# Attention and mixture-of-experts layer on eight cores: where weight-cast pieces are dealt, when chunk 0's weights load, and expert weight loads in halves

## The chip, the cores and the metric

The kernel runs on all eight cores of one Trainium2 chip. Each core computes one half of one of four sequences; the cores do not exchange data. Times are device microseconds of the slowest core; a profiled execution shows what every engine and DMA queue of that core did.

## The reference

Input X is 4 sequences of 2048 tokens with 2048 features. Two residual layers follow each other, each with a layer norm ahead of it.

```
n = layernorm(x)
q, k, v = split(n @ W_in.T + b_in)         # rotary on the first half of q's and k's features
A = sum over tokens (k / |k| * v)          # one row per sequence
x = x + n + ((A * q) @ W_out.T + b_out)
n = layernorm(x)
top2 = the two experts of eight with the largest n @ gate_w.T, weights by softmax
x = x + n_2 where n_2 = sum over top2 of weight * (n @ expert_w[e] + expert_b[e])
```

## The kernel before, in words

Five engines run hand-ordered programs: TensorE (PE), ScalarE (ACT), VectorE (DVE), GpSimd (POOL) and SyncE (SP). Semaphores order them. DMAs are issued from three of them, each with a queue of its own in the trace: POOL (q0, the only one that can change the type on the way, f32 to bf16), SP (q1) and ACT (q10).

**Attention.** PE makes K and V for all 2048 tokens and Q for the core's own 1024, by weight tiles of 128 output features (`wr`, a ring of ten buffers). There are 48 tiles with a sequence number `seq`: 0 to 15 for K, 16 to 31 for V, 32 to 47 for Q. In V a tile is used for four groups of 16 matmuls, in Q for two. POOL issues the load of tile `seq` when PE has finished tile `seq - 10` (L995 and L1002); the load turns f32 into bf16.

**Pieces.** In the same loop (L1007 to L1010) POOL issues `piece()`, a DMA from DRAM to DRAM that turns one half row block of an expert's weights from f32 (`e_w`) to bf16 (`e_wb`), 832 KB as written. 32 pieces, two for each of 16 pairs (chunk c, expert e) in the list `CAST`, are dealt: one a tile for `seq` 18 to 41, and a second one for the even `seq` up to 32. The W_out parts (`wo`, 2 MB as written) are issued from the same queue at `seq` 29, 33, 37 and 41 (L1014).

**Out projection.** After the last Q group, SP loads four x tiles and the bias row block `bo` (L1117 to L1123), 1 MB each, POOL issues four chunk-0 weight loads (L1022), and PE does 8 token tiles of four groups (L322). DVE adds x, ACT and DVE do the second layer norm, PE transposes it (L334) and makes the logits. The next x tiles follow when the stores of the tile four back have landed.

**Routing.** DVE sorts the 2048 (token, expert) assignments of the core into 23 slots of 128 rows by expert; a slot has one expert only. POOL gathers each slot's rows (`xg`, L1049).

**Expert stage.** The output features are cut into five chunks of 416 (the last 384) columns. Loop: chunk c outer, slot j inner. PE does 16 matmuls and a bias matmul for a slot, ACT scales the result into one of four staging buffers `stg` (L596), POOL scatters it to DRAM (`yd`, L1067), and ACT may use a staging buffer again when its scatter has landed. In chunk 0 each slot also has 16 transposes of a later slot, and a gather eight slots ahead. Weights of all eight experts lie in a ring of eight buffers, one per expert. Chunk c+1's weights are loaded during chunk c, from `e_wb` where a pair is in `CAST`, else from `e_w` in f32. An indirect load takes row numbers computed from the routing: experts 0 to 5 are loaded at slots `EARLY` if their slots are over by then, and a second, late load at the slots `LATE` skips what has been loaded; experts 6 and 7 load at slots 21 and 22. SP, beside it, reads `yd` back, adds x through DVE and writes the output.

Before, the f32 loads in the stage are: none for chunk 1, experts 4 to 7 for chunk 2, all for chunks 3 and 4. Chunk 0: experts 0 to 3 by POOL in f32, 4 to 7 by ACT from `e_wb` (L599 to L602).

Of the kernel before, what the change touches and what calls it, by code (L numbers as in the profile page):

```python
# [6 lines left out]
F32 = mybir.dt.float32  # L7
BF16 = mybir.dt.bfloat16
U32 = mybir.dt.uint32
# [13 lines left out]
ND = 16  # L23
# [15 lines left out]
CAST = [(0, e) for e in range(4, NE)] + [(1, e) for e in range(NE)] + [(2, e) for e in range(4)]  # L39
# [11 lines left out]
def buf(e):  # L51
    return (e + 4) % 8
# [6 lines left out]
class Program:  # L59
# [8 lines left out]
    def declare(self):  # L68
# [68 lines left out]
        def pack(o, end, items):  # L137
# [32 lines left out]
            ("early", [128, NE], F32), ("wrow", [128, NE], F32), ("skip", [128, 2, NE], F32), ("ends", [128, NE], F32),  # L170
# [4 lines left out]
            ("wid", [128, 2, NE], U32), ("gs", [128, NS], F32), ("eh", [128, NS], BF16),  # L175
# [6 lines left out]
        self.e_wb = [nc.dram_tensor(f"e_wb{c}", [n, 128, ND * WC[c]], BF16).ap() for c, n in enumerate((4, NE, 4))]  # L182
# [36 lines left out]
    def S(self, n):  # L219
        return self.small["s_" + n]  # L220
# [7 lines left out]
    def landed(self, c, e):  # L228

        return 16 * (5 + (1 if e < 4 else 0) + c * (2 if e < len(EARLY) else 1))  # L230
# [226 lines left out]
    def act(self, s):  # L457
# [157 lines left out]
    def dve(self, v):  # L615
# [14 lines left out]
        for e in range(NE):  # L630
            v.memset(sm["early"][:, e:e + 1], float(EARLY[e] + 1 if e < len(EARLY) else 0))
        v.tensor_scalar(out=sm["wrow"][:, :], in0=sm["iota_e"][:, :], scalar1=128.0, scalar2=sm["iota_p"][:, 0:1],
                        op0=ALU.mult, op1=ALU.add)
        v.memset(sm["eps"][:, :], LN_EPS)
# [261 lines left out]
        for k in range(2):  # L896
            o = v.scalar_tensor_tensor(out=sm["wid"][:, k, :], in0=sm["skip"][:, k, :], scalar=4096.0,
                                       in1=sm["wrow"][:, :], op0=ALU.mult, op1=ALU.add)
# [62 lines left out]
    def pool(self, g):  # L961
# [22 lines left out]
        def piece():  # L984
            c, e, h = left.pop(0)
            n = ND * WC[c] // 2
            g.dma_start(out=self.e_wb[c][e - 4 * (c == 0), :, h * n:(h + 1) * n],
                        in_=self.e_w[c][e, :, h * n:(h + 1) * n]).then_inc(self.d_pc[e], 16)
# [30 lines left out]
        lim_w = g.to_reg(NE * 128 - 1)  # L1019

        def load0(e):
            g.dma_start(out=self.wbuf(buf(e), 0), in_=self.e_w[0][e]).then_inc(self.d_w[buf(e)], 16)  # L1022

        def load(c, e, late):

            if (c, e) in CAST:
                src = self.e_wb[c]
                g.wait_ge(self.d_pc[e], 32 * (c + 1) if e >= 4 else 32 * c)
# [12 lines left out]
        assert not left  # L1041
# [21 lines left out]
        for c in range(NC):  # L1063
            for j in range(NS):
# [147 lines left out]
def _lay_out(W_in, b_in, W_out, b_out, gate_w, expert_w, expert_b):  # L1212
# [23 lines left out]
    def table(f):  # L1236
# [9 lines left out]
        **{f"e_w{c}": np.stack([by_width(expert_w[e], c) for e in range(NE)]) for c in range(NC)},  # L1246
# [25 lines left out]
```

## Time and profile before

| | |
|---|---|
| Median of three runs | 1343.14 us (1340.65 to 1350.64) |
| Profiled execution | 1338.49 us, span of its slowest core 1336.9 us |
| Spans of the eight cores | 1316.3 to 1336.9 us |
| PE busy | 1133.2 us, 85% of the span |
| DVE, ACT, POOL busy | 397.2, 306.1, 253.4 us |
| DMA queue q0 (POOL) | 150.06 MB, 64.9% of 16 engines' span |
| DMA queues q1 (SP), q10 (ACT) | 78.68 MB, 18.1%; 6.82 MB, 1.6% |

All times are of core 0, counted from its first instruction. The bytes of a DMA are those written. A DMA's "us to landing" runs from its issue to its semaphore, so it holds the time in which it stood behind others in its queue.

### The profile page before, as it was taken

What the parts mean: (1) busy time and instruction counts of PE and PEld (TensorE: products, weight loads), DVE (VectorE), ACT (ScalarE), POOL (GpSimd) and SP (SyncE); (2) the same over time, 40 slices, a digit from 0 to 9 for tenths busy, and PEclk for the clock granted to TensorE, in tenths of its full rate; (3) what the DMA queues carried; (4) which work ended last, traced back from release to release, by engine and by line L of the source; (5) the groups of instructions that cost most, each with busy time, mean ns of one, the idle gap of its engine ahead of it and who ended that gap; (6) DMA issues with size and microseconds to landing.
All of it is one profiled execution on the core that took longest, in us unless ns stands there. A gap on an engine that the chain in (4) does not pass through costs nothing.

```text
span 1336.9 us, 17592 instructions; the slowest of 8 cores (1316.3 to 1336.9 us)
## 1 busy us (share of the span) xinstructions
PE 1133.2 (85%) x5963; PEld 549.9 (41%) x5963; DVE 397.2 (30%) x853; ACT 306.1 (23%) x361; POOL 253.4 (19%) x300
## 2 busy tenths in 40 slices
PE   1899999999999999999489936999987876785793
PEld 1444444444444444444144424555433332332351
DVE  4466223336544444400346651110000000000022
ACT  4566335430000001222043322332110111111120
POOL 2000001001001000000000004555443234132341
PEclk9999999999999999999789977999988887888896
DMA  8954479999999999973994258997989998999866
GB/s 226 244 161 158 66 107 117 119 123 160 122 141 119 140 126 142 130 126 83 209 259 158 95 200 274 297 244 267 312 178 191 203 219 157 202 205 220 170 206 209
DMA packets 58449, 236.68 MB, mean 177 GB/s; under 512 B 11927, under 2 KB 22327, under 8 KB 49536
## 3 DMA queue, kind: packets, MB, share of 16 engines
q0 software_dynamic: 31712, 150.06, 64.9%
q1 hardware_dynamic: 26080, 78.68, 18.1%
q10 hardware_dynamic: 576, 6.82, 1.6%
q8 instruction: 56, 0.92, 0.3%
q14 instruction: 25, 0.20, 0.1%
HBM read 361.65 MB, written 72.35 MB: 325 GB/s over the span
## 4 chain that ended last, share of the span: by engine, by line
PE 58%; DMA 27%; DVE 4%; issue 4%; ACT 3%; DVEq 2%; POOL 1%; another core or an unknown queue 1%; SPq 0%; ACTq 0%; POOLq 0%
PE ps L274 40%; DMA yd<-stg,dst 13%; PE ps L431 10%; DMA ring<-e_w,wid 6%; PE ps L322 4%; DMA x<-x_all 3%; DMA xs<-x_all 3%; PE ptr L401 1%; PE ps L434 1%; DVE bn L762 1%; DMA xg<-x2d,idx 1%; DVEq L769 1%; POOL yd L1067 1%; POOL ring L1033 1%
## 5 line engine op out<-in xcount | busy, mean ns | idle before, releaser
L274 PE MATMUL ps<-xlnT,wr 128*128 128x512 bf16 x2560 | 559.8, 381 | 9.7 <-ACT xlnT L478 8.4
L431 PE MATMUL ps<-ring,xg 128*128 x1840 | 373.4, 360 | 76.6 <-DMA ring<-e_w,wid 40.3
L274 PEld LDWEIGHTS ps<-xlnT,wr 128*128 128x128 bf16 x2560 | 250.9, 98 | 313.7 <-issue 18.2
L431 PEld LDWEIGHTS ps<-ring,xg 128*128 128x128 bf16 x1840 | 182.9, 103 | 238.4 <-issue 130.2
L1067 POOL DMA_INDIRECT yd<-stg,dst x115 | 119.7, 1041 | 260.6 <-ACT stg L596 236.8
L596 ACT ACTIVATE stg<-ps,gs 128x416 f32<-128x416 f32 (+1 forms) x115 | 67.8, 602 | 409.0 <-DMA yd<-stg,dst 281.2
L946 DVE TENSOR_TENSOR xc<-xc,y 128x832 f32<-128x832 f32 x16 | 16.4, 1027 | 359.8 <-DMA y<-yd 359.8
L322 PE MATMUL ps<-wo,yT 128*128 128x512 bf16 x512 | 118.3, 389 | 5.6 <-DVE x L755 4.2
L701 DVE SCALAR_TENSOR_TENSOR pb<-ps,bcol,kT 128x512 bf16<-128x512 f32 x64 | 47.9, 750 | 110.6 <-PE ps L274 110.6
L322 PEld LDWEIGHTS ps<-wo,yT 128*128 128x128 bf16 x512 | 49.9, 100 | 65.5 <-issue 12.3
L486 ACT ACTIVATE kT<-ps,bcol 128x512 bf16<-128x512 f32 x64 | 43.9, 685 | 123.2 <-PE ps L274 123.2
L545 ACT ACTIVATE qs<-ps,bcol 128x512 bf16<-128x512 f32 x16 | 10.9, 687 | 251.7 <-PE ps L274 251.7
L1049 POOL DMA_INDIRECT xg<-x2d,idx x23 | 22.5, 980 | 181.3 <-issue 180.7
L693 DVE TENSOR_TENSOR acc<-acc,sq 128x2048 f32<-128x2048 f32 x15 | 34.4, 2292 | 66.4 <-ACT sq L516 65.7
L261 PE MATMUL ptr<-ident,xln 128*128 128x128 bf16 x256 | 20.1, 242 | 31.7 <-ACT xln L465 31.7
L715 DVE SCALAR_TENSOR_TENSOR junk<-pb,acc 128x512 bf16<-128x512 bf16 x64 | 44.3, 693 | 6.2
L642 DVE BATCH_NORM_STATS2 bn<-xs 128x6 f32<-128x512 f32 x64 | 39.6, 681 | 21.6 <-DMA xs<-x_all 20.6
L1002 POOL DMA_DIRECT2D wr<-w_v x16 | 8.7, 542 | 185.5 <-PE ps L274 185.5
L1033 POOL DMA_INDIRECT ring<-e_w,wid x34 | 36.6, 1078 | 37.7 <-DMA ring<-e_w,wid 28.3
L749 DVE TENSOR_TENSOR x<-x,bo 128x2048 f32<-128x2048 f32 x8 | 18.0, 2245 | 79.0 <-DMA bo<-b_o 72.2
L401 PE MATMUL ptr<-ident,xg 128*128 128x128 bf16 x368 | 26.1, 227 | 17.1 <-DMA xg<-x2d,idx 15.2
L926 DVE COPY xg<-ptr 128x1024 bf16<-128x1024 bf16 x23 | 15.9, 692 | 82.5 <-PE ptr L401 60.7
(152 smaller groups left out, 591.8 us busy)
## 6 DMA issues: line engine op xcount, KB each, us to landing
e_wb<-e_w POOLq DMA_DIRECT2D x32, 832.0 KB, 33.4
xs<-x_all SPq DMA_DIRECT2D x16, 1024.0 KB, 10.7
y<-yd SPq DMA_DIRECT2D x32, 416.0 KB
wr<-w_k POOLq DMA_DIRECT2D x16, 512.0 KB, 26.6
wr<-w_v POOLq DMA_DIRECT2D x16, 512.0 KB, 10.6
wo<-w_o POOLq DMA_DIRECT2D x4, 2048.0 KB, 62.9
wr<-w_q POOLq DMA_DIRECT2D x16, 512.0 KB, 53.1
x<-x_all SPq DMA_DIRECT2D x8, 1024.0 KB, 6.4
```

The lines of the kernel that those rows point to most:

```text
L274: mm = te.matmul(ps[:, :], self.wr[seq % NR][:, dc, :], xh[:, dc, lo:lo + CH], start=(dc == 0), stop=(dc == ND - 1))
L322: mm = te.matmul(ps[:, :], self.yT[:, dc, t * 128:(t + 1) * 128], self.wo[q][:, dc, :], start=(dc == 0), stop=(dc == ND - 1))
L401: tr = te.transpose(self.ps_tr(b)[:, i * 128:(i + 1) * 128], self.xg[j][:, dc * 128:(dc + 1) * 128], sm["ident"][:, :])
L431: te.matmul(ps[:, 0:W], self.xg[j][:, dc * 128:(dc + 1) * 128], self.ring[:, bass.ds(v - self.RB, W * 2)].bitcast(BF16), start=(dc == 0), ...
L486: s.activation(out=self.kT[:, o, c * CH:(c + 1) * CH], in_=self.ps[G % NB][:, :], func=AF.Identity, bias=sm["bcol"][:, o:o + 1]).then_inc( ...
L596: s.activation(out=self.stg[n % NSTG][:, 0:WC[c]], in_=self.ps[G % NB][:, 0:WC[c]], func=AF.Identity, scale=sm["gs"][:, j:j + 1]).then_inc ...
L642: v.bn_stats(out=sm["bn6"][:, 6 * c:6 * c + 6], in_=xs[:, c * 512:(c + 1) * 512])
L693: v.tensor_add(out=self.acc[:, :], in0=self.acc[:, :], in1=self.sq[n % 2][:, :]).then_inc(S("add"), 1)
L701: v.scalar_tensor_tensor(out=self.pb[n % NPB][:, :], in0=self.ps[G % NB][:, :], scalar=sm["bcol"][:, 16 + o:17 + o], in1=self.kT[:, o, c * ...
L715: v.scalar_tensor_tensor(out=self.junk[:, :], in0=self.pb[n % NPB][:, :], scalar=1.0, in1=self.acc[:, c * CH:(c + 1) * CH], op0=ALU.mult, ...
L1033: g.indirect_dma_start(out=self.wbuf(buf(e), c), out_offset=None, in_=src.rearrange("e p f -> (e p) f"), in_offset=bass.IndirectOffsetOnAx ...
L1067: g.indirect_dma_start(out=self.yd[c], out_offset=bass.IndirectOffsetOnAxis(ap=sm["dst"][:, j:j + 1], axis=0), in_=self.stg[n % NSTG][:, 0 ...
```

## The change

The list of pairs to cast becomes 22 pairs (44 pieces) over all five chunks; for each chunk the experts from `CAST_FROM[c]` up. So the f32 loads in the expert stage are experts 0 to 5 for chunk 1, 0 to 2 for chunks 2 and 3, 0 and 1 for chunk 4. POOL issues two pieces a tile for `seq` 18 to 25, then one, with a second at even `seq` 26 to 32, on to `seq` 47, and the last two after the chunk-0 loads. Experts stand in reverse order in `e_w`, so that one row number serves both sources.

POOL waits for the first four x tiles before its four chunk-0 loads. ACT issues experts 4 and 5 where it issued all four, and 6 and 7 behind the first slot's copy.

Each indirect weight load becomes two of half a row; of an early load the second half is issued one slot later. The row numbers `wid` have four variants instead of two.

```diff
-CAST = [(0, e) for e in range(4, NE)] + [(1, e) for e in range(NE)] + [(2, e) for e in range(4)]
+CAST_FROM = [4, 6, 3, 3, 2]
+CAST = [(c, e) for c in range(NC) for e in range(CAST_FROM[c], NE)]
...
-        for e in range(4, NE):
+        def load0(e):
             s.wait_ge(self.d_pc[e], 32)
-            s.dma_start(out=self.wbuf(buf(e), 0), in_=self.e_wb[0][e - 4]).then_inc(self.d_first[e], 16)
+            s.dma_start(out=self.wbuf(buf(e), 0), in_=self.e_wb[0][NE - 1 - e]).then_inc(self.d_first[e], 16)
+        load0(4)
+        load0(5)
         s.wait_ge(S("dif"), 1)
...
         untranspose3(0)
+        load0(6)
+        load0(7)
         untranspose3(1)
...
-            if 18 <= seq < 42:
+            if 18 <= seq:
                 piece()
-            if 18 <= seq < 34 and seq % 2 == 0:
+            if 18 <= seq < 26 or 26 <= seq < 34 and seq % 2 == 0:
                 piece()
...
-            if late and e < len(EARLY):
-                g.wait_ge(self.d_w[buf(e)], self.landed(c, e) - 16)
-            g.indirect_dma_start(out=self.wbuf(buf(e), c), out_offset=None, in_=src.rearrange("e p f -> (e p) f"),
-                                 in_offset=bass.IndirectOffsetOnAxis(ap=sm["wid"][:, late, e:e + 1], axis=0),
+            if late and h == 0 and e < len(EARLY):
+                g.wait_ge(self.d_w[buf(e)], self.landed(c, e) - 32)
+            n = ND * WC[c] // 2
+            g.indirect_dma_start(out=self.wbuf(buf(e), c)[:, h * n:(h + 1) * n], out_offset=None,
+                                 in_=src.rearrange("e p (h f) -> (e p h) f", h=2),
+                                 in_offset=bass.IndirectOffsetOnAxis(ap=sm["wid"][:, 2 * late + h, e:e + 1], axis=0),
...
         g.wait_ge(S("qr"), 8)
+        for i in range(4):
+            g.wait_ge(self.d_xi[i], 16)
         for e in range(4):
             load0(e)
-        assert not left
+        while left:
+            piece()
...
                     if j in EARLY:
-                        load(c + 1, EARLY.index(j), 0)
+                        load(c + 1, EARLY.index(j), 0, 0)
+                    if j - 1 in EARLY:
+                        load(c + 1, EARLY.index(j - 1), 0, 1)
                     if j in LATE:
-                        load(c + 1, LATE.index(j), 1)
+                        load(c + 1, LATE.index(j), 1, 0)
+                        load(c + 1, LATE.index(j), 1, 1)
```

## Rows read from the trace of the kernel before

**Rows 1.** The page, DMA engines' busy tenths in 40 slices of 33.4 us

```profile
DMA  8954479999999999973994258997989998999866
```

**Rows 2.** Timeline of POOL, 400 to 520 us: start, us, instruction, count

```profile
401.82 0.54 POOL L1014 DMA_DIRECT2D wo<-w_o  x1
...
511.77 0.53 POOL L987 DMA_DIRECT2D e_wb<-e_w  x1
512.44 0.53 POOL L1014 DMA_DIRECT2D wo<-w_o  x1
518.15 0.53 POOL L1002 DMA_DIRECT2D wr<-w_q  x1 [5.18 <-PE ps L274]
```

**Rows 3.** DMA issues at 401, 511, 512 and 518 us: KB, us to landing

```profile
wo<-w_o POOLq DMA_DIRECT2D x1, 2048.0 KB, 62.2
...
wo<-w_o POOLq DMA_DIRECT2D x1, 2048.0 KB, 64.9
e_wb<-e_w POOLq DMA_DIRECT2D x1, 832.0 KB, 53.0
...
wr<-w_q POOLq DMA_DIRECT2D x1, 512.0 KB, 62.6
```

**Rows 4.** PE's DMA wait from 500 us, the chain in Q, a window's busy times

```profile
PE ps L274 <- DMA wr<-w_q: 1.2, 1, 1.2
...
581.00 41.61 PE ps L274 x192
...
594.00:622.00 28.00, 28.00 (x131) 12.68 (x130) 0.00 (x0) 6.22 (x8) 0.00 (x0) 1.00 0.01 3
```

**Rows 5.** Chain of waits, out projection (start, us); a window (last: clock, DMA, GB/s)

```profile
624.04 43.31 DMA x<-x_all
...
671.66 1.86 PE ptr L334 x16
...
690.96 0.89 PE ptr L334 x16
...
707.64 0.89 PE ptr L334 x16
...
625.00:630.00 5.00, 5.00 (x25) 2.25 (x24) 0.00 (x0) 2.09 (x1) 0.50 (x1) 1.00 1.10 320
```

**Rows 6.** Chain of waits, the first gather after routing

```profile
800.10 12.95 DMA xg<-x2d,idx
```

**Rows 7.** Chunks 0 to 4: us, PE, PEld, DVE, ACT, POOL busy, clock, DMA, GB/s

```profile
817.30:912.70 95.40, 93.50 (x746) 55.42 (x744) 15.73 (x25) 33.10 (x44) 48.43 (x49) 1.00 0.86 253
912.70:999.00 86.30, 79.97 (x426) 39.43 (x425) 7.72 (x8) 13.86 (x23) 38.84 (x38) 0.98 0.96 268
999.00:1120.80 121.80, 89.13 (x394) 41.23 (x393) 8.33 (x9) 13.53 (x24) 40.42 (x39) 0.82 0.97 197
1120.80:1238.20 117.40, 88.66 (x392) 40.94 (x391) 8.11 (x9) 13.32 (x24) 38.93 (x39) 0.83 0.97 197
1238.20:1314.10 75.90, 67.31 (x355) 34.62 (x353) 8.74 (x9) 13.15 (x23) 27.50 (x27) 0.92 0.77 195
```

**Rows 8.** DMA queues in chunks 2, 4 and 1: packets, MB, share

```profile
q0 software_dynamic: 3520, 17.06, 79.2%
q1 hardware_dynamic: 2816, 6.82, 17.2%
...
q0 software_dynamic: 1926, 6.30, 38.8%
...
q0 software_dynamic: 3376, 17.05, 73.5%
```

**Rows 9.** Chain of waits, two successive slots of chunk 1

```profile
909.37 2.92 PE ps L431 x16
912.57 2.92 PE ps L431 x16
```

**Rows 10.** Timeline of POOL, an indirect weight load and its gap

```profile
1064.01 1.05 POOL L1033 DMA_INDIRECT ring<-e_w,wid  x1 [0.30 <-ACT stg L596]
```

More of the change, by code:

```diff
@@ L169, in declare @@
             ("gsum", [128, NS], F32), ("low", [128, 2 * NE, NE], F32), ("cmp", [128, NS, NE], F32),
-            ("early", [128, NE], F32), ("wrow", [128, NE], F32), ("skip", [128, 2, NE], F32), ("ends", [128, NE], F32),
+            ("early", [128, NE], F32), ("wrow", [128, 2, NE], F32), ("skip", [128, 2, NE], F32), ("ends", [128, NE], F32),
         ])
@@ L174, in declare @@
             ("ident", [128, 128], BF16), ("idx", [128, NS], U32), ("dst", [128, NS], U32), ("tab", [128, 24], I32),
-            ("wid", [128, 2, NE], U32), ("gs", [128, NS], F32), ("eh", [128, NS], BF16),
+            ("wid", [128, 4, NE], U32), ("gs", [128, NS], F32), ("eh", [128, NS], BF16),
         ])
@@ L181, in declare @@
         self.yd = [nc.dram_tensor(f"yd{c}", [2 * TO, WC[c]], F32).ap() for c in range(NC)]
-        self.e_wb = [nc.dram_tensor(f"e_wb{c}", [n, 128, ND * WC[c]], BF16).ap() for c, n in enumerate((4, NE, 4))]
+        self.e_wb = [nc.dram_tensor(f"e_wb{c}", [n, 128, ND * WC[c]], BF16).ap() for c, n in enumerate(NE - a for a in CAST_FROM)]
         self.ps = [nc.alloc_psum_tensor(f"ps{i}", [128, 512], F32) for i in range(NB)]
@@ L228, in landed @@
     def landed(self, c, e):
-        return 16 * (5 + (1 if e < 4 else 0) + c * (2 if e < len(EARLY) else 1))
+        return 16 * (5 + (1 if e < 4 else 0) + 2 * c * (2 if e < len(EARLY) else 1))
     def bank_free(self, te, G):
@@ L631, in dve @@
             v.memset(sm["early"][:, e:e + 1], float(EARLY[e] + 1 if e < len(EARLY) else 0))
-        v.tensor_scalar(out=sm["wrow"][:, :], in0=sm["iota_e"][:, :], scalar1=128.0, scalar2=sm["iota_p"][:, 0:1],
+        v.tensor_scalar(out=sm["wrow"][:, 0, :], in0=sm["iota_e"][:, :], scalar1=-128.0, scalar2=sm["iota_p"][:, 0:1],
                         op0=ALU.mult, op1=ALU.add)
+        v.drain()
+        v.tensor_scalar(out=sm["wrow"][:, 1, :], in0=sm["wrow"][:, 0, :], scalar1=2.0,
+                        scalar2=256.0 * (NE - 1) + 1.0, op0=ALU.mult, op1=ALU.add)
+        v.drain()
+        v.tensor_scalar(out=sm["wrow"][:, 0, :], in0=sm["wrow"][:, 1, :], scalar1=-1.0, scalar2=None, op0=ALU.add)
         v.memset(sm["eps"][:, :], LN_EPS)
@@ L896, in dve @@
         for k in range(2):
-            o = v.scalar_tensor_tensor(out=sm["wid"][:, k, :], in0=sm["skip"][:, k, :], scalar=4096.0,
-                                       in1=sm["wrow"][:, :], op0=ALU.mult, op1=ALU.add)
+            for h in range(2):
+                o = v.scalar_tensor_tensor(out=sm["wid"][:, 2 * k + h, :], in0=sm["skip"][:, k, :], scalar=4096.0,
+                                           in1=sm["wrow"][:, h, :], op0=ALU.mult, op1=ALU.add)
         o.then_inc(S("wid"), 1)
@@ L986, in piece @@
             n = ND * WC[c] // 2
-            g.dma_start(out=self.e_wb[c][e - 4 * (c == 0), :, h * n:(h + 1) * n],
-                        in_=self.e_w[c][e, :, h * n:(h + 1) * n]).then_inc(self.d_pc[e], 16)
+            g.dma_start(out=self.e_wb[c][NE - 1 - e, :, h * n:(h + 1) * n],
+                        in_=self.e_w[c][NE - 1 - e, :, h * n:(h + 1) * n]).then_inc(self.d_pc[e], 16)
         for seq in range(48):
@@ L1017, in pool, with load @@
         lim_y = g.to_reg(2 * TO - 1)
-        lim_w = g.to_reg(NE * 128 - 1)
+        lim_w = g.to_reg(NE * 256 - 1)
         def load0(e):
-            g.dma_start(out=self.wbuf(buf(e), 0), in_=self.e_w[0][e]).then_inc(self.d_w[buf(e)], 16)
-        def load(c, e, late):
+            g.dma_start(out=self.wbuf(buf(e), 0), in_=self.e_w[0][NE - 1 - e]).then_inc(self.d_w[buf(e)], 16)
+        def load(c, e, late, h):
             if (c, e) in CAST:
                 src = self.e_wb[c]
-                g.wait_ge(self.d_pc[e], 32 * (c + 1) if e >= 4 else 32 * c)
+                g.wait_ge(self.d_pc[e], 32 * sum((i, e) in CAST for i in range(c + 1)))
             else:
                 src = self.e_w[c]
-            if late and e < len(EARLY):
-                g.wait_ge(self.d_w[buf(e)], self.landed(c, e) - 16)
-            g.indirect_dma_start(out=self.wbuf(buf(e), c), out_offset=None, in_=src.rearrange("e p f -> (e p) f"),
-                                 in_offset=bass.IndirectOffsetOnAxis(ap=sm["wid"][:, late, e:e + 1], axis=0),
+            if late and h == 0 and e < len(EARLY):
[4 more added lines that the diff above has]
+                                 in_offset=bass.IndirectOffsetOnAxis(ap=sm["wid"][:, 2 * late + h, e:e + 1], axis=0),
                                  bounds_check=lim_w, oob_is_err=False).then_inc(self.d_w[buf(e)], 16)
@@ L1245, in _lay_out @@
         g_w=np.ascontiguousarray(gate_w.T.reshape(ND, 128, NE).transpose(1, 0, 2).reshape(128, ND * NE)),
-        **{f"e_w{c}": np.stack([by_width(expert_w[e], c) for e in range(NE)]) for c in range(NC)},
+        **{f"e_w{c}": np.stack([by_width(expert_w[NE - 1 - e], c) for e in range(NE)]) for c in range(NC)},
         e_b=np.ascontiguousarray(expert_b)), table(np.cos), table(np.sin)
```

## The prediction

> **What bounds the kernel now.** First the page's row of DMA activity by slices [rows 1]: from slice 5 to slice 17 the 16 DMA engines are nine tenths busy or more, then come an idle hole, and then, from slice 23 to the end, a second full stretch. So I read the queue of GpSimd (POOL) in time order. In the V and Q stages PE never lacks data but once: the Q tile of sequence number 42, issued at 518.15 us and landed 62.6 us later, came at 580.8 and cost PE a wait of 1.2 us [rows 2, 3, 4]. That queue has no slack left at that point. It is empty again from 594 us to the end of the Q stage at 622.6 [rows 4], after which POOL issues the four chunk-0 loads. The out projection then stands still for x tiles that land beside those loads [rows 5]. After routing, PE waits 13 us for the first gather [rows 6]. In the expert stage the five chunks take 95, 86, 122, 117 and 76 us [rows 7]; chunks 2 and 3, during which eight f32 loads land, have the DMA engines 97% busy and PE 73 and 76%. A slot at full clock takes 3.2 us [rows 9], so 23 slots need 74 us. DMA time is what the change shifts about.
>
> **Price of a piece.** The queue works in order, so landings give service times. The w_o part issued at 401.82 landed at 464.0, the piece issued at 511.77 at 564.8, the next w_o part at 577.3, the next Q tile at 580.8 [rows 2, 3]. A w_o part (2048 KB) therefore takes 12.5 us and a 512 KB tile 3.2. Between 464.0 and 564.8 lie eight tiles, eight pieces and one w_o part: (100.8 - 12.5 - 8 x 3.2) / 8 = **7.8 us a piece**; for the 384-wide chunk 7.8 x 384/416 = 7.2.
>
> **1. Twelve more pieces.** Two a tile instead of 1.5 in sequence 18 to 25 makes four more ahead of tile 42; 34 to 41 keep one each; 42 to 47 get one each (six more); two come after the chunk-0 loads. The queue was busy throughout [rows 1], so nothing absorbs them: tile 42 lands 4 x 7.8 = 31 us later, less 2 because some pieces ahead are now 384 wide, so at 610. Each tile after it follows a piece, 7.2 + 3.2 = 10.4 us: tile 47 lands at 662. PE takes 6.9 us for a tile (192 matmuls in 41.6 us are six [rows 4]) and is ready earlier every time, so the Q stage ends at 669 instead of 622.6. With 2 us for a clock that falls in the gaps (0.82 is granted in the gapped chunk 2 [rows 7]): **+48 us**. Bounds: +30 if the extra pieces cost what a tile does by byte (832/512 x 3.2 = 5.2 us), +54 at 8.5 us a piece.
>
> **2. Chunk-0 loads after the x tiles.** Now POOL waits for four x tiles before its loads. Behind that wait on POOL stand only these loads, two pieces and gathers that are due 130 us later. The transposes of token tiles 0 and 1 start 49 and 68 us after the Q stage [rows 5], because x0, the bias row block, x1 and x2 (4 MB) needed until 667.4, some 94 GB/s, while the stretch before the loads got under way ran at 320 [rows 5]. Alone, five MB take 16 us; tile 0's transposes come after seven groups of 3.47 us, tile 1's 16.7 us (the later period) after them: 42 instead of 68, a gain of 26. But the four loads (10.8 us each, part 4) and two pieces, some 59 us of DMA time, now stand beside the steady part, where each token tile moves 2.6 MB in 16.7 us, or 156 GB/s. At the 94 GB/s that such a neighbour left, x tiles 5 and 6 come about 13 us late. **-13 us**; bounds -25 (no collision) and -5.
> The Trainium skill (DMA: Bandwidth & Descriptors, Queues, rings and completion order) says that each DMA engine changes between queues packet by packet, which fits the 94 against 320 GB/s. By it the many 1,664-byte packets of the x1 stores would each wait out a packet of a weight load, and this term would be some -7.
>
> **3. Two of ACT's four bf16 loads later.** Before, four loads of 1664 KB are in flight when the first gather is issued at 800.1 and lands 12.95 us later [rows 6]. With two, they are done by about 800 (5.3 us each, below), and the gather needs about 5: **-8 us**, bounds -10 and -5. Experts 6 and 7 are first needed in slots 6 and 8, some 25 us after ACT issues their loads; the 10.6 us move into chunk 0 (counted next).
>
> **4. Expert loads.** Let f be one f32 load, g one bf16 load, s a chunk's scatters. Queue 0 took 96.5 us in chunk 2 (8 f + s), 29.4 us in chunk 4 (two f and s, at 384/416) and 63.4 in chunk 1 (2 f + 6 g + s) [rows 7, 8]. That gives f = 10.8, s = 10.1, g = 5.3. Other queues took 21 us of chunk 2. Three slots with one f32 load then want 10.8 + 1.3 + 2.7 = 14.8 us of DMA against 9.6 of PE; with a bf16 load 9.3, which PE covers. Check on chunk 2 before: two late f32 loads of chunk 1, six periods, three free slots: 21.6 + 88.8 + 9.6 = 120, measured 121.8.
> After the change f32 loads fall from 0, 4, 8, 8 to 6, 3, 3, 2 in chunks 0 to 3. Chunk 1 and 2: two free slots, three f32 periods, twelve covered slots, 6.4 + 44.4 + 38.4 = 89 each; chunk 3: 84; chunk 4: 68. Chunk 0 has gathers besides (1.6 us each at 320 GB/s): 17 us in three slots against PE's 12.3; over six periods, with the two ACT loads and less the cover of four staging buffers (13 us), 95 + 24 = 119. Sum 449 instead of 496.
>
> **5. Half loads.** The bytes are the same. POOL issues 112 loads instead of 56, 1.05 us and a 0.3 us gap each [rows 10]. In slots 17 to 22 it had 13 instructions (17.5 us) against 19.2 of PE; now 20 (27 us). It falls some 8 us behind at a chunk's end, with scatters queued behind it, ACT behind those, and PE behind ACT; four staging buffers cover most of it: 4 us a chunk, +16. Bounds 0 and +40. The gain of shorter waits behind half a load I put at nothing, as the stretches where they matter want DMA time, not order. Parts 4 and 5: **-31 us**, bounds -50 and -8.
> The few VectorE instructions for the second index row cost nothing: those at the start lie behind the first x tile, those in routing are under 0.5 us.
>
> **Sum:** 48 - 13 - 8 - 31 = **-4 us**. The profiled execution took 1338.5 us (span 1336.9), 0.35% under the median; against the median of 1343.1 the time is **1339 us**.
>
> **Rivals.** *A, the expert stage pays back in full* (faster): POOL keeps pace and chunk 0 hides half of its excess (-50), and the out projection has no collision (-25): 1343 + 48 - 25 - 8 - 50 = 1308. For it: idle POOL in chunks 2 and 3, and chunk 0's DMA at 86% [rows 7]. Against: six loads of 10.8 us in chunk 0.
> *B, the added pieces do not hold up the Q tiles* (faster): a piece occupies the queue for far less than the spacing of landings says, so the ten pieces fit into its waits. At a tile's 3.2 us each, tile 47 lands at 626 and Q ends 10 us later: 1343 + 10 - 52 = 1301. Against it: 7.8 us from landings, and the one wait of PE already there. The Trainium skill (DMA: Bandwidth & Descriptors, Anatomy of one DMA) gives 2.0 us and bytes over 436 GB/s for a transfer, about 2 us for a queued 832 KB piece; the measured spacing is four times that.
> *C, POOL becomes the bound at the chunk ends* (slower): 27 us of issuing for six slots, plus the wait in slot 20 for expert 5's halves, of which the second now starts a slot later. It decides once POOL's lag and a scatter's landing exceed the 13 us of staging; at 10 us in each of four chunks parts 4 and 5 give only -8: 1343 + 48 - 13 - 8 - 8 = 1362. For it: 7 more instructions in these slots. Against: in DMA-bound chunks the lag costs nothing.
>
> **How the numbers follow.** Forecast 0.44 (its own range 1327 to 1352), A 0.24, B 0.08, C 0.24. A change within 1% (13 us, about what a measurement of this kernel can tell from none) is 1330 to 1357. Faster: 0.06 of the forecast, 0.22 of A, 0.08 of B = 0.36. Slower: 0.02 and 0.20 of C = 0.22. Same: 0.42. The range runs from 1306 (half of A and B lie under it, some 0.12) to 1364 (some 0.08 over it).
>
> **What would show it.** Idle PE on w_q tiles of about 45 us in the Q stage, landing one by one 10 us apart, and DMA busy through the former hole; tile 0's transposes about 26 us after the Q stage and a stall near token tile 3 or 4; a first gather of 5 us; chunks near 120, 93, 93, 87, 70 us. Wrong would be: no PE wait in Q (B), chunk 0 under 105 us (A), or POOL busy without gaps at the ends of chunks while ACT waits for staging (C).

## The result: 2.5% slower, and the profile after

The changed kernel takes **1382.6 us** in the median (1377.8 to 1408.0), the kernel before in the same comparison 1346.9: a ratio of **1.025, interval [1.020, 1.030]**. In some executions a die of the chip runs slower, whatever the kernel; the ratios here are of the other executions. I had forecast 1339 us and a range up to 1364. The profiled execution took 1382.2 us; its slowest core is now core 7, with a span of 1380.6 us. The others lie between 1352 and 1377.

From the page of the changed kernel (core 7): DMA slices, packets, queue 0, and the row of the Q stage's matmuls (busy, mean ns, then idle time before them).

```profile
DMA  9944469999999999999799727999699899899664
...
DMA packets 68242, 246.14 MB, mean 178 GB/s; under 512 B 16122, under 2 KB 26457, under 8 KB 63424
...
q0 software_dynamic: 41504, 159.51, 67.1%
...
L275 PE MATMUL ps<-xlnT,wr 128*128 128x512 bf16 x2560 | 568.5, 385 | 56.5 <-DMA wr<-w_q 37.6
```

The hole of [rows 1], slices of 7 and 3 tenths at 568 to 635 us, is filled: both are 9 now. Queue 0 moves 9.5 MB more than the 150.06 MB before, which is twelve pieces of 0.8 MB. The packets under 512 B were 11,927 and are 16,122.

I split every core's time at four events that the trace shows: the first x tile's issue (end of the Q stage), the first gather's issue, the first transposes of gathered rows, and the copy of the last slot of each chunk. Core 0 before, and after core 0 and core 7, which sets the time, in us:

| | before, core 0 | forecast | after, core 0 | after, core 7 |
|---|---|---|---|---|
| Q stage ends at | 622.7 | 671 | 678.1 | 673.4 |
| from there to the first gather's issue | 177.4 | 164 | 177.2 | 174.9 |
| first gather to first transposes | 13.1 | 5 | 6.1 | 6.1 |
| chunk 0 (from the first transposes) | 99.5 | 123 | 134.9 | 133.8 |
| chunks 1 to 4 together | 401.4 | 347 | 350.0 | 371.1 |
| last slot's copy | 1314.1 | 1310 | 1346.3 | 1359.3 |

The forecast column is the prediction's terms on the times before (chunks 1 to 4: 330 plus 16 for the half loads). Against it core 7 is 49 us late: 3 in the Q stage, 10 in the out projection, 1 at the gather, 35 in the expert stage.

**The Q stage** went as forecast. PE's waits for DMA on core 0, 60 to 680 us (total, times, longest), and four of PE's last groups of Q on core 7 (start, us, idle before):

```profile
PE ps L275 <- DMA wr<-w_q: 42.3, 10, 15.2
```

```profile
636.22 7.07 PE L275 MATMUL ps<-xlnT,wr 128*128 128x512 bf16 x32 [3.81 <-DMA wr<-w_q]
646.45 7.07 PE L275 MATMUL ps<-xlnT,wr 128*128 128x512 bf16 x32 [3.16 <-DMA wr<-w_q]
656.63 7.07 PE L275 MATMUL ps<-xlnT,wr 128*128 128x512 bf16 x32 [3.12 <-DMA wr<-w_q]
666.18 7.07 PE L275 MATMUL ps<-xlnT,wr 128*128 128x512 bf16 x32 [2.48 <-DMA wr<-w_q]
```

The one wait of 1.2 us in [rows 4] has become ten of 42 us, and the last tiles come 10.2, 10.2 and 9.6 us apart: a piece and a tile, 10.4 by the sum.

**The out projection** gained nothing. The timeline of SP on core 7 (start, us, instruction), the chain of waits there, and the DMA issues and queues of 692 to 712 us (KB, us to landing; packets, MB, share):

```profile
704.06 0.37 SPq L1147 DMA_DIRECT2D x1a<-x  x1
...
711.60 0.32 SPq L1152 DMA_DIRECT2D x2d<-xln  x1
759.53 0.33 SPq L1138 DMA_DIRECT2D x<-x_all  x1
```

```profile
711.92 47.53 another core or an unknown queue
759.53 6.34 DMA x<-x_all
```

```profile
q0 software_dynamic: 210, 2.58, 85.1%
...
x1a<-x SPq DMA_DIRECT2D x1, 832.0 KB, 53.2
x1b<-x SPq DMA_DIRECT2D x1, 192.0 KB, 55.0
```

Tile 1's rows are stored at 704 us. The store needs 53 us, SP waits for it, and only at 759.5 can it issue x tile 5. The chain calls the 47.5 us "another core or an unknown queue", but SP's rows show what they are: the x1 store, beside the four chunk-0 loads.

**The expert stage.** Five chunks of core 0, in the columns of [rows 7], and chunk 3 of core 7:

```profile
861.40:996.30 134.90, 107.93 (x777) 64.86 (x778) 16.42 (x26) 34.80 (x45) 61.80 (x63) 0.90 0.96 216
996.30:1093.10 96.80, 86.04 (x426) 41.27 (x424) 8.20 (x8) 13.66 (x23) 49.79 (x49) 0.93 0.92 237
1093.10:1190.00 96.90, 80.53 (x392) 38.59 (x392) 8.28 (x8) 13.63 (x24) 53.56 (x54) 0.91 0.94 249
1190.00:1276.40 86.40, 76.56 (x397) 37.83 (x398) 6.16 (x6) 13.64 (x24) 52.51 (x53) 0.96 0.94 260
1276.40:1346.30 69.90, 64.68 (x353) 33.65 (x351) 10.25 (x10) 13.28 (x23) 33.47 (x33) 0.95 0.66 223
```

```profile
1181.90:1283.60 101.70, 76.89 (x362) 34.64 (x362) 8.20 (x8) 13.56 (x23) 57.83 (x57) 0.83 0.87 242
```

Chunks 2 and 3 fell from 122 and 117 us to 97 and 86 on core 0; chunk 0 rose by 35. On core 7 there is something that no row of before has. Shown are PE there at the end of chunk 2, PE's largest wait of that core's whole expert stage, and POOL in the same microseconds:

```profile
1181.96 0.34 PE L432 MATMUL ps<-ring,xg 128*128 x1 [2.96 <-issue]
1184.15 0.51 PE L432 MATMUL ps<-ring,xg 128*128 x1 [1.85 <-issue]
1187.05 0.50 PE L435 MATMUL ps<-eb,eh 8*128 8x416 bf16 x1 [2.40 <-issue]
1189.97 0.51 PE L432 MATMUL ps<-ring,xg 128*128 x1 [2.42 <-issue]
```

```profile
PE ps L432 <- issue: 58.5, 52, 3.1
```

```profile
1184.73 1.01 POOL L1085 DMA_INDIRECT yd<-stg,dst  x1 [0.27 <-issue]
1186.01 1.01 POOL L1047 DMA_INDIRECT ring<-e_wb,wid  x1 [0.27 <-issue]
1187.29 0.99 POOL L1047 DMA_INDIRECT ring<-e_wb,wid  x1 [0.27 <-issue]
1188.55 1.01 POOL L1085 DMA_INDIRECT yd<-stg,dst  x1 [0.27 <-issue]
```

POOL issues one indirect DMA after another without a pause (rival C's sign), and PE, which waits for nothing that the profile shows, issues one matmul every 2 to 3 us. Below these are called issue waits. They stand on cores 4 to 7 (34 to 64 us in the stage), and on cores 0 to 3 not at all.

POOL's run of issues alone does not make them. On core 0 POOL issues just as densely at the end of that chunk, and PE is busy throughout; a window of core 0 in the columns of [rows 7]:

```profile
1180.00:1184.00 4.00, 4.00 (x23) 1.87 (x20) 0.00 (x0) 0.61 (x1) 3.09 (x4) 1.00 1.05 408
```

Nor does a late load of instructions show: core 7's DMA view from 1178 to 1204 us has packets of POOL's and SP's queues alone, and none of an instruction queue.

### The profile page after: what moved, and what is told of

Its sections match the earlier page's. It is cut to its first block, busy times and chain, and to the rows that moved or that the text cites. A ratio compares the mean times of both kernels' runs of the same rounds, so it can differ in the third digit from the quotient of the medians.

```text
span 1380.6 us, 17704 instructions; the slowest of 8 cores (1352.3 to 1380.6 us)
## 1 busy us (share of the span) xinstructions
PE 1137.3 (82%) x5963; PEld 546.5 (40%) x5963; DVE 398.0 (29%) x857; ACT 306.3 (22%) x361; POOL 314.4 (23%) x368
## 3 DMA queue, kind: packets, MB, share of 16 engines
q0 software_dynamic: 41504, 159.51, 67.1%
## 4 chain that ended last, share of the span: by engine, by line
PE 61%; DMA 16%; issue 8%; another core or an unknown queue 7%; ACT 3%; DVE 3%; DVEq 1%; POOL 1%; SPq 0%; ACTq 0%; POOLq 0%
PE ps L275 39%; PE ps L432 15%; DMA yd<-stg,dst 10%; PE ps L323 4%; DMA xs<-x_all 3%; DMA xg<-x2d,idx 2%; PE ps L435 1%; ACT xln L466 1%; PE ptr L262 1%; DVE bn L774 1%; DMA fin<-yd 1%; ACT stg L597 1%; ACT xlnT L479 1%; DVEq L781 0%
## 5 line engine op out<-in xcount | busy, mean ns | idle before, releaser
L275 PE MATMUL ps<-xlnT,wr 128*128 128x512 bf16 x2560 | 568.5, 385 | 56.5 <-DMA wr<-w_q 37.6
L432 PE MATMUL ps<-ring,xg 128*128 x1840 | 369.5, 352 | 65.1 <-issue 58.5
L432 PEld LDWEIGHTS ps<-ring,xg 128*128 128x128 bf16 x1840 | 177.6, 101 | 228.3 <-issue 119.9
L1085 POOL DMA_INDIRECT yd<-stg,dst x115 | 117.8, 1024 | 200.7 <-ACT stg L597 178.8
L323 PE MATMUL ps<-wo,yT 128*128 128x512 bf16 x512 | 114.8, 381 | 1.3 <-ACT yT L549 1.3
L1047 POOL DMA_INDIRECT ring<-e_w,wid x56 | 57.5, 1027 | 32.6 <-DMA ring<-e_w,wid 17.9
L1047 POOL DMA_INDIRECT ring<-e_wb,wid x56 | 58.5, 1045 | 15.1 <-issue 14.9
```

Source lines behind the costliest of these rows:

```text
L275: mm = te.matmul(ps[:, :], self.wr[seq % NR][:, dc, :], xh[:, dc, lo:lo + CH], start=(dc == 0), stop=(dc == ND - 1))
L323: mm = te.matmul(ps[:, :], self.yT[:, dc, t * 128:(t + 1) * 128], self.wo[q][:, dc, :], start=(dc == 0), stop=(dc == ND - 1))
L432: te.matmul(ps[:, 0:W], self.xg[j][:, dc * 128:(dc + 1) * 128], self.ring[:, bass.ds(v - self.RB, W * 2)].bitcast(BF16), start=(dc == 0), ...
L1047: g.indirect_dma_start(out=self.wbuf(buf(e), c)[:, h * n:(h + 1) * n], out_offset=None, in_=src.rearrange("e p (h f) -> (e p h) f", h=2), ...
L1085: g.indirect_dma_start(out=self.yd[c], out_offset=bass.IndirectOffsetOnAxis(ap=sm["dst"][:, j:j + 1], axis=0), in_=self.stg[n % NSTG][:, 0 ...
```

## The experiments

Twelve kernels in four groups, each group on one chip beside runs of the kernel before: in the record's numbers the first on chip 1, the second on chip 3, the last two on chip 13.

### The cast list and the half loads, each alone

**pieces_only**: the new cast list and dealing; full-row loads and chunk-0 loads as before.

```diff
-CAST = [(0, e) for e in range(4, NE)] + [(1, e) for e in range(NE)] + [(2, e) for e in range(4)]
+CAST_FROM = [4, 6, 3, 3, 2]
+CAST = [(c, e) for c in range(NC) for e in range(CAST_FROM[c], NE)]
```

> The changed cast list and dealing alone: full-row loads, chunk-0 loads of POOL and ACT where they were before. Theory T (the half loads cost time at the chunk ends): Q stage 46 us later, out projection as long as before (0 to +5 us for two pieces behind its loads), first gather unchanged, expert stage about 30 us shorter on both dies, so some 20 us slower than before, ratio 1.015. Rival R (the half loads cost nothing, and what is missing in the expert stage is lost in chunk 0 to six f32 loads): expert stage at most 16 us shorter, ratio 1.025 to 1.03.

Ratio 1.010 [1.004, 1.016]. The Q stage ends at 669 to 676 us on all cores. Its profiled execution took 1422.7 us, its other four 1358 to 1367.5. In the profiled one cores 4 and 5 lose 71 and 79 us to PE's issue waits and end at 1400 and 1421 us; in the other four they end at 1348 to 1366, so waits of this size are not in every execution of a kernel. On the other six cores the expert stage takes 451 to 465 us, 458 in the mean (496 before).

**full_rows**: the whole change but the half loads.

```diff
-                        load(c + 1, EARLY.index(j), 0, 0)
-                    if j - 1 in EARLY:
-                        load(c + 1, EARLY.index(j - 1), 0, 1)
+                        load(c + 1, EARLY.index(j), 0)
```

> The changed kernel with each indirect weight load in one piece again. T: chunk ends lose their stalls, and the waits of PE on issue that only cores 4 to 7 show go with them; expert stage 15 to 25 us shorter than in the changed kernel, ratio to before about 1.012. R: same time as the changed kernel, ratio 1.025.

Ratio 1.0066 [1.003, 1.010]. So the half loads cost 1.8%, some 25 us. The expert stage is 466 us in the mean of eight cores; PE's issue waits are 7 us or less on every core. Its chunks 1 to 4 on core 0:

```profile
999.80:1089.00 89.20, 82.82 (x427) 40.24 (x426) 6.15 (x6) 13.71 (x23) 37.71 (x38) 0.96 0.96 246
1089.00:1180.30 91.30, 78.02 (x394) 37.90 (x393) 7.44 (x8) 13.52 (x23) 40.22 (x40) 0.93 0.99 256
1180.30:1262.90 82.60, 76.70 (x389) 37.30 (x387) 6.92 (x7) 13.36 (x23) 37.06 (x38) 0.95 0.97 267
1262.90:1325.70 62.80, 62.68 (x359) 33.11 (x358) 10.26 (x10) 13.16 (x23) 27.81 (x27) 1.00 0.75 235
```

These are 89, 91, 83 and 63 us (the last 62 to 66 over the cores) where the prediction had 89, 89, 84 and 68.

**halves_only**: the kernel before with half loads and, of the rest of the change, the reversed order of the experts alone (so of chunk 2 experts 4 to 7 are cast and not 0 to 3).

```diff
-                        load(c + 1, EARLY.index(j), 0)
+                        load(c + 1, EARLY.index(j), 0, 0)
+                    if j - 1 in EARLY:
+                        load(c + 1, EARLY.index(j - 1), 0, 1)
```

> The kernel before with each indirect weight load in two halves (cast set of the old size and dealing; of chunk 2 experts 4 to 7 are cast instead of 0 to 3, because of the reversed rows). T: 10 to 25 us slower than before, all of it in the expert stage at the ends of chunks, ratio 1.007 to 1.02. R: no difference, ratio 0.995 to 1.005.

Ratio 1.014 [1.007, 1.020]. On cores 0 to 3 the expert stage takes 493 to 504 us, the same as before (493 to 503); on cores 4 to 7 it takes 514 to 523, with 11 to 31 us of issue waits in PE. In this version, which waits for DMA, POOL's added instructions alone cost nothing that shows on cores 0 to 3; what is longer on cores 4 to 7 is chunk 0, where PE's issue waits are (116 to 120 us instead of 97 to 100).

### The out projection

**x_first**: the changed kernel, but POOL issues the chunk-0 loads only when all eight x tiles have landed.

```diff
         for i in range(4):
-            g.wait_ge(self.d_xi[i], 16)
+            g.wait_ge(self.d_xi[i], 32)
```

> The changed kernel, but POOL issues its four chunk-0 loads only when all eight x tiles have landed. T (the stores of the x1 tiles, in packets of 1,664 bytes, get one packet for each 26 KB row of the loads, so x tile 5 comes 20 us late): no stall at token tile 3, first gather 21 to 26 us sooner after the Q stage than in the changed kernel, ratio to before about 1.007. Rival: the stall comes from the two pieces or from SP's own order; then the stage stays within 5 us and the ratio at 1.025.

Ratio 1.025 [1.018, 1.031]: a **miss**. Tile 0's transposes come 25 us after the Q stage and the next five 16.2 to 16.7 us apart, so the stall at x tile 5 is gone. But on core 0 it is back at tile 6, in ACT and then PE (idle before, in brackets):

```profile
813.20 2.09 ACT L582 ACTIVATE xln<-x,negm,rstd 128x2048 bf16<-128x2048 f32 x1 [23.38 <-DMA x2d<-xln]
```

```profile
815.55 1.86 PE L335 MATMUL ptr<-ident,xln 128*128 128x128 bf16 x16 [17.83 <-ACT xln L582]
```

Now the store of the normalised tile, `x2d`, stands beside the loads. Whatever store meets them waits, so the next kernel changes the loads' rows instead of their time.

**load0_quarter**: the changed kernel, but each of POOL's four chunk-0 loads is four loads of a quarter row.

```diff
-            g.dma_start(out=self.wbuf(buf(e), 0), in_=self.e_w[0][NE - 1 - e]).then_inc(self.d_w[buf(e)], 16)
+            n = ND * WC[0] // 4
+            for h in range(4):
+                g.dma_start(out=self.wbuf(buf(e), 0)[:, h * n:(h + 1) * n],
+                            in_=self.e_w[0][NE - 1 - e, :, h * n:(h + 1) * n]).then_inc(self.d_w[buf(e)], 16)
```

> The changed kernel with each of POOL's four chunk-0 loads cut into four by columns, so that a row is 6.6 KB of f32 instead of 26.6; same bytes, same place. Theory P (the DMA engines take one packet of each queue in turn, so a store packet waits out one row): the stall at token tile 3 falls from 21 to about 5 us and the first gather comes 15 to 20 us sooner after the Q stage (158 to 162 us instead of 175). Rival (the stores wait because the loads take the bandwidth, whatever the size of a row): 175 us as before. Ratio to before 1.010 by P, 1.025 by the rival; the half loads and the Q stage stay as they are.

Ratio 1.019 [1.006, 1.031], too wide to tell 1.010 from 1.025; the trace tells. From the end of the Q stage to the first gather's issue the eight cores take 162 to 167 us, against 173 to 178 in the changed kernel. Its queue 0 and tile 1's x1a store on core 7, from 680 to 700 us:

```profile
q0 software_dynamic: 675, 2.03, 62.7%
...
x1a<-x SPq DMA_DIRECT2D x1, 832.0 KB, 20.2
```

Queue 0's packets are 2.03 MB / 675 = 3.0 KB here and were 2.58 MB / 210 = 12.3 KB on core 7 of the changed kernel; tile 1's x1a store lands after 20.2 us instead of 53.2 (18 to 21 over the cores, against 50 to 56).

**chunk0_only**: the kernel before with the order of chunk 0's loads alone: POOL's four after the first x tiles and in quarter rows, two of ACT's four later. Old number and dealing of pieces (with the experts reversed, so of chunk 2 experts 4 to 7 are cast), full rows in the expert stage.

```diff
+        for i in range(4):
+            g.wait_ge(self.d_xi[i], 16)
         for e in range(4):
             load0(e)
```

> The kernel before with the chunk-0 loads as in the change and POOL's in quarter rows: old number and dealing of pieces, full-row expert loads (of chunk 2 experts 4 to 7 cast instead of 0 to 3). P: the Q stage ends at 623 us as before, first gather issued 155 to 160 us after it instead of 177, landed 7 us later instead of 13: 24 to 29 us faster than before, ratio 0.979 to 0.983. Rival (nothing is gained in the out projection): 6 us, ratio 0.995.

Ratio **0.981** [0.972, 0.989]. From the end of the Q stage to the first gather's issue it takes 150 to 155 us, 25 less than before, and no DMA stands among the longest pieces of the chain of waits there. Two of its pieces on core 0 (start, us): PE runs the first seven groups without a gap, then the first transposes.

```profile
622.55 24.80 PE ps L323 x112
647.35 1.05 PE ptr L335 x16
```

No kernel has the later loads in full rows without the added pieces, so how the 25 us divide between quarter rows and a queue without those pieces is not shown.

**tail_first**: the changed kernel with the last two pieces ahead of the chunk-0 loads (full rows) instead of behind them.

```diff
+        while left:
+            piece()
         lim_y = g.to_reg(2 * TO - 1)
```

> The changed kernel with its last two pieces issued right behind the last w_q tile, ahead of the four chunk-0 loads, which stay full rows. Theory P (what starves the x1 stores are the long rows of the loads, one after another): the stretch from the end of the Q stage to the first gather gains little, 170 to 176 us against 173 to 178, because the loads' rows of 26 KB still stand beside the stores; ratio 1.018 to 1.025. Rival (the two trailing pieces are what starves them): the stretch falls to 150 to 156 us as where quarter-row loads stand alone, ratio 1.005 to 1.01.

Its executions spread from 1370 to 1404 us, too far for a ratio. The stretch takes 169 to 174 us: with full rows the order of the two pieces is worth 3 or 4 us. Here cores 0 to 3 have the issue waits in PE (31 to 48 us), and cores 4 to 7 none.

### What a half load costs

**no_late**: the changed kernel without the late loads of experts 0 to 5. On these inputs all 48 of them skip every row, so on these inputs no data is left out, but for other routings it would be.

```diff
-                    if j in LATE:
+                    if j in LATE and LATE.index(j) >= len(EARLY):
```

> The changed kernel without the late loads of experts 0 to 5, which with this input are all skipped row by row (leaves out a path that other routings need). Theory L (the half loads cost through the 48 skipped late halves: POOL's issue time at the chunk ends and 128 small packets each): chunks 1, 2 and 4 come down to the times of full_rows or below (89, 91, 63 us), and PE's waits on issue on cores 4 to 7 go, so ratio to before 1.00 to 1.01. Rival H (the half rows themselves are slower in the DMA engines): chunks and issue waits as in the changed kernel, ratio 1.02 to 1.025.

Ratio **0.995** [0.991, 0.999], faster than either theory had it. On core 0 queue 0 has 6,912 packets fewer than the 41,504 of the changed kernel and only 0.02 MB less data:

```profile
q0 software_dynamic: 34592, 159.49, 69.4%
```

48 x 128 for the skipped rows and 48 x 16 others make exactly 6,912, so a skipped row is a packet too (late_full, with 24 skipped loads fewer, has 3,456 packets fewer). Chunks 1 and 4 on core 0:

```profile
982.70:1069.10 86.40, 83.60 (x437) 40.86 (x435) 6.16 (x6) 13.64 (x23) 41.79 (x41) 0.98 1.01 265
...
1236.90:1298.20 61.30, 60.00 (x343) 31.61 (x341) 12.17 (x12) 13.05 (x23) 25.27 (x25) 1.00 0.74 238
```

The stage takes 449 us in the mean of eight cores. What leaves together here, and isn't told apart, are POOL's issuing, the packets, and POOL's waits for the early load ahead of each late one (24 us on core 0 of the changed kernel).

**late_full**: half loads where they carry data, one full row for each late load of experts 0 to 5, so 24 skipped loads instead of 48.

```diff
             if late and h == 0 and e < len(EARLY):
-                g.wait_ge(self.d_w[buf(e)], self.landed(c, e) - 32)
+                g.wait_ge(self.d_w[buf(e)], self.landed(c, e) - 16)
+                g.indirect_dma_start(out=self.wbuf(buf(e), c), ...)
+                return
```

> The changed kernel with the early loads still in halves, but each late load of experts 0 to 5 as one full row: 24 skipped late loads in the expert stage instead of 48, early ones as in the change. Theory S (what halving costs is the second skipped late load: its issue on POOL at the end of a chunk and its 128 small packets): the expert stage takes about 464 us on cores 0 to 3, as with full rows throughout, against 482 in the changed kernel and 447 without any skipped late load; the issue waits of PE on cores 4 to 7 nearly vanish; ratio to the kernel before 1.005 to 1.012. Theory E (it is the early load's second half, a slot later, that costs): expert stage about 480, issue waits stay, ratio 1.02 to 1.025.

Ratio 1.020 [1.010, 1.030], and the stage 474 us in the mean of cores 4 to 7, which have no issue waits: **neither theory**. On cores without those waits the stage took 447 us with no skipped late loads (and half early loads; cores 0 to 3 of no_late), 474 with 24, 483 with 48 (cores 0 to 3 of the changed kernel), and 466 with 24 and full early loads. So of the 17 us between full rows and half rows about 8 belong to the early halves and 9 to the late ones. This division is rough: it compares single executions on different chips, and the cores of one execution lie 5 to 19 us apart. Cores 0 to 3 have issue waits again, on core 0:

```profile
PE ps L432 <- issue: 18.1, 30, 1.5
```

### Pieces in other places, and the repairs together

**moved_pieces**: chunk0_only with ten more pieces, six in the K stage once 14 tiles are normalised, four behind the last Q tile.

```diff
-CAST_FROM = [4, 0, 4]
+CAST_FROM = [4, 3, 4, 4, 4]
...
+            if seq == NR:
+                g.wait_ge(S("xln"), 14)
+                for _ in range(6):
+                    piece()
...
+        for _ in range(4):
+            piece()
```

> chunk0_only with ten pieces more, placed where the queue is idle in the trace of before: six in the K stage, four behind the last Q tile; 21 pairs cast, f32 loads 3, 4, 4, 4 in chunks 0 to 3. If the Q stage was lengthened by the order of the queue alone, it ends within 4 us of before. Expert stage by 5.5 us a load: chunks near 117, 92, 95, 95, 64 us, 463 instead of 499. With the out projection as in chunk0_only: 55 to 65 us faster than before, ratio 0.953 to 0.96. If the pieces are dear wherever they stand: Q stage 20 us or more later, ratio 0.97 or above.

Ratio **0.970** [0.962, 0.979], 1295.5 us in the median: it beats both kernels. The Q stage ends at 626 to 633 us, some 8 us later than in chunk0_only, which is more than the 4 expected, and the ratio falls short of the 0.953 to 0.96 expected; the stretch to the first gather's issue stays at 151 to 155; the expert stage takes 471 to 479 us against 493 to 505, where 463 was expected. PE's wait for Q tiles on core 0 is one:

```profile
PE ps L275 <- DMA wr<-w_q: 3.4, 1, 3.4
```

**more_pieces**: ten pieces in the K stage instead of six, two more pairs cast for chunk 1.

```diff
-CAST_FROM = [4, 3, 4, 4, 4]
+CAST_FROM = [4, 1, 4, 4, 4]
...
-                for _ in range(6):
+                for _ in range(10):
```

> The kernel with moved pieces, with ten instead of six pieces in the K stage and two more pairs cast for chunk 1 (so one f32 load in chunk 0 instead of three). If a piece in the K stage is as dear as in V (the K stage has no slack behind the normalised tiles), the Q stage ends 10 to 20 us later and the ratio is 0.97 to 0.98. If the K stage has room, the Q stage ends within 3 us of the kernel with six (629), chunk 0 takes 117 instead of 128 us, and the ratio is 0.96 to 0.965.

Ratio 0.990 [0.981, 0.998]. Chunk 0 takes 114 to 121 us, as expected of one f32 load, but the Q stage ends at 659 to 670: the four added pieces cost 36 us in the mean, somewhat above the 4 x 7.8 us of the sum. PE's waits on core 0, 60 to 680 us:

```profile
PE ps L275 <- DMA wr<-w_q: 23.8, 4, 15.0
PE ps L275 <- DMA wr<-w_k: 11.5, 1, 11.5
```

**repaired**: the changed kernel with full rows, quarter-row chunk-0 loads, and the last two pieces ahead of those. Its diff is those of full_rows, load0_quarter and tail_first.

> The changed kernel with three repairs together: full-row loads in the expert stage, chunk 0's four loads by POOL as quarter rows, and the last two pieces ahead of those loads instead of behind them; the longer cast list and its dealing stay. If the terms found so far add up: Q stage ends near 672 us (nothing done there), 151 to 154 us from there to the first gather (174 in the changed kernel), expert stage 460 to 468 us, so about 1315 us on an undisturbed core, ratio 0.983 to 0.992. If the trailing pieces were not what the quarter rows still missed, the stretch after Q stays at 162 to 166 us and the ratio is 0.995 to 1.00.

Ratio 1.001 [0.997, 1.004]. The expert stage is at the upper end of the expectation (466 to 473 us, 468 in the mean), the stretch to the first gather is not: 159 to 165 us, near the expectation's second case. The chain of waits on its slowest core 1 (start, us) shows two things:

```profile
673.77 18.38 DMA bo<-b_o
...
710.71 26.44 DMA x1b<-x
738.53 25.91 DMA x1b<-x
```

The pieces are still in the queue when SP loads the bias row block, so this takes 18.4 us (8.9 in chunk0_only) and tile 0's transposes come 31.5 us after the Q stage instead of 25.9. The two x1 stores then take some 26 us each. In chunk0_only SP's rows show stores of 23 and 25 us there too, but the loads start 9 us earlier after the end of the Q stage, and so does what waits for the stores: x tile 6 is issued 81 us after the Q stage there and 91 here.

## Why the prediction was wrong, step by step

Of the 49 us by which core 7 misses the forecast, 3 lie in part 1, 11 in parts 2 and 3, and 35 in parts 4 and 5: 11 in chunk 0, and 24 in chunks 1 to 4, of which core 0 shows only 3.

**1. Twelve more pieces, +48: right.** The Q stage ends 42 to 56 us later than before, 51 in the mean of the cores, by tiles that land one by one 10 us apart. The price of 7.8 us a piece, from landings, holds, and rival B with it fell: ten waits of PE stand where there was one of 1.2 us. (The landings that the prediction used give 3.4 us for a tile, 577.3 to 580.8, where it had 3.2 by bytes; a piece is then 7.6 us, which changes little. Nor does the sum hang on the slices of [rows 1], whose full stretches begin at slice 7 and 26, and not at 5 and 23.) The estimate from the Trainium skill (DMA: Bandwidth & Descriptors, Anatomy of one DMA), about 2 us for a queued piece by bytes over 436 GB/s, is not what these traces show: 10.2 us for a piece and a tile. The prediction took a queue without slack; more_pieces shows the same in the K stage, whose DMA was less full before, once ten pieces stand there instead of six.

**2. Chunk-0 loads after the x tiles, -13: wrong, it gave 0 to 2.** This is the step that failed first. Its first half was right: without the loads tile 0 and tile 1 come as worked out, and chunk0_only gains the full 25 us that rival A had. What failed is the sentence that with such a neighbour the x tiles come "about 13 us late": the collision took back nearly the whole 26 us. I took the 94 GB/s that x tiles got in [rows 5] as what any transfer gets beside the loads. On core 7 the x1 stores got 1024 KB in 55 us, 19 GB/s.

The two differ in their packets: the store goes out as 1,664-byte pieces of rows, 512 of them for x1a, 32 for each of 16 engines; a chunk-0 load has 128 rows, 8 for each engine if they are dealt evenly, so the four have 32. At 10.8 us a load, one such row takes 1.35 us (1.30 by queue 0's row in the result: 85.1% of 16 engines for 20 us, over 210 packets). By this estimate a store that passes one packet between two rows of a load needs 32 x 1.35 = 43 us, about as long as the four loads take together, and with quarter rows 32 x 0.34 = 11 us. Measured were 53 and 20, some 10 us more in both; x tile 4, 1 MB, stands ahead of the store in SP's queue, and its share isn't told apart. So the estimate has the right order but not the size. load0_quarter (the same bytes, a quarter of the row) shows that the row length matters, and x_first that the time of the loads doesn't while their rows are long. The Trainium skill (DMA: Bandwidth & Descriptors, Queues, rings and completion order) says that an engine changes queues only after a whole packet. The trace agrees with it, as far as packets here are rows, and the prediction used it too weakly: the -7 worked out by it was nearer, but was not taken through to the number of packets.

A row that I did not read would have said so ahead of time: tile 0's x1a store in the kernel before, the one that stood beside the four loads. The DMA issues of 645 to 650 us:

```profile
x1a<-x SPq DMA_DIRECT2D x1, 832.0 KB, 36.1
```

**3. Two ACT loads later, -8: right.** The first gather takes 5 to 7 us instead of 10 to 14.

**4. Fewer f32 loads, -47 without the half loads: two thirds to four fifths of it came.** full_rows has 463 us on core 0 against 501 before (-38), and 466 against 496 in the mean of the eight cores (-30). Chunks 1 to 4 were as worked out, 326 us on core 0 against 330. Chunk 0 was not: 35 us above before in the changed kernel and 37 in full_rows, where the prediction had 24. By the prediction's own terms the mis-sized one is the 13 us that four staging buffers were to cover; without it the sum is +37. No run changes the number of staging buffers, so this is worked out and not tested. By the experiments chunk 0 takes 110 us with no f32 load in it, 117 with one, 128 with three and 135 with six, so the two ACT loads cost about their 10.6 and the f32 loads about 4 us each (pieces_only, whose ACT loads stay ahead of the stage, has 128 with six).

**5. Half loads, +16: too small.** Where PE has no issue waits they cost 17 us, as said, though by the rough division above half of that comes from the early halves, for which the sum had no term of their own, and half from the late ones. What no term had are PE's issue waits, 34 to 64 us on four cores. They make core 7's stage 505 us, 20 more than core 0's, and with it the time of the program. All six profiled kernels with half loads and skipped late loads (the changed one, x_first, load0_quarter, halves_only, late_full, tail_first) have such waits, 11 to 64 us, on the four cores of one die, four times on cores 4 to 7 and twice on cores 0 to 3. Without the skipped loads (no_late) they are 17 us at most. Of the seven kernels with full rows six have at most 14 us on any core, and one, pieces_only, has 71 and 79 on two cores, in an execution at least 55 us longer than its others. So half loads go with these waits, but they are not the only thing that brings them; why PE then issues slowly stays open. Which die has them goes with the chip that a group of kernels ran on, and not with the kernel: on chips 1 and 3 it is always cores 4 to 7, on chip 13 always cores 0 to 3, and that holds for the waits of over 1 us in the kernels with full rows too. (The record names no chip for the changed kernel's own runs.) The trace adds that POOL issues without a pause meanwhile, which on core 0 it does without harm, and that the DMA engines are half idle for part of it. Three windows of core 7 in the midst of it, in the columns of [rows 7]:

```profile
1180.00:1184.00 4.00, 0.34 (x1) 0.19 (x2) 0.00 (x0) 0.61 (x1) 3.19 (x4) 0.99 0.97 290
1184.00:1188.00 4.00, 1.00 (x2) 0.10 (x1) 0.00 (x0) 0.00 (x0) 3.19 (x4) 0.50 0.51 133
1188.00:1192.00 4.00, 0.51 (x1) 0.21 (x2) 0.00 (x0) 0.00 (x0) 3.19 (x4) 0.50 0.25 70
```

The granted clock is 0.50, the lower level (1.2 GHz), in the last two, but 0.99 in the first, in which PE's pace had already gone (one matmul): the clock follows the stall.

**The rivals.** C, priced at 1362 us, was the nearest: POOL does run without gaps at the chunks' ends, and on core 7 the stage gains nothing. But ACT's staging is not the main way in which it reaches PE there. A and B did not happen. The range ended at 1364 because I added C's price to an out projection that gained 13 us; with the collision at 0 and C together, the prediction's own terms give 1375. The two were never put together as one case.

**The sum again**, with what was measured on core 7: 51 - 3 - 7 + 4 = +45 us by the table, against the forecast's -4. The table sets core 7 after beside core 0 before, as the two that set the time; the medians are 36 us apart.

## What to carry to other kernels

Before a load is moved beside other transfers, compare the row lengths of the two, not only their bytes: beside rows of 13 KB a store in 1.7 KB rows took 53 us, beside rows of 3 KB 20 us, and splitting the loads' rows turned a move worth 0 to 2 us into one worth 13, and 25 where no added pieces stand in the queue. A queue that is full in one stage has a price for each transfer put into it, read from landings; look for a stage whose queue is empty, and count how much fits (here ten added pieces cost 8 us, fourteen 44). Don't halve an indirect DMA whose rows are mostly skipped: a skipped load still costs a packet for each row and 1.3 us of POOL's issuing.

## What was new about the hardware

- A skipped row of an indirect load is still a packet: 48 skipped half loads leave exactly 6,912 packets. Without these loads the expert stage is some 36 us shorter on cores without issue waits (447 against 483), their issuing and POOL's waits ahead of them included.
- PE can issue one matmul every 2 to 3 us for 20 us, waiting for nothing that the profile shows, on cores of one die and none of the other, and the die goes with the chip (cores 4 to 7 in the groups on chips 1 and 3, cores 0 to 3 in those on chip 13). Runs of back-to-back indirect DMAs on POOL stand beside it, but also on cores where PE runs freely.
- One DMA's time to landing depends on its neighbour's row length: tile 1's 832 KB store took 53.2 us beside long rows and 20.2 beside rows a quarter as long on core 7; tile 0's, which goes ahead of the loads, took 4.0 in tail_first.
